# No sort by source: messages in edge order, equal sources summed per 512 edges and added to a cleared node table

### What does this kernel compute?

```python
# layer 0
filt = silu(attr @ Wf1 + bf1) @ Wf2 + bf2          # (25000, 256)
msg = x[dst] * filt
agg = segment_sum(msg, src, 50000)
h = silu(agg @ Wu1 + bu1) @ Wu2 + bu2              # every node
x1 = layernorm(x + x + batchnorm(h))               # mean and variance over the nodes
# layer 1
e = relu((x1[dst] - x1[src]) @ theta_w.T + theta_b + x1[src] @ phi_w.T + phi_b)
out = layernorm(x1 + where(isfinite(m := segment_max(e, dst, 50000)), m, 0))
```

### Which lines change?

- `sorted0`, `d_sorted` and the sort by source are gone. Two node tables are cleared at the start: `agg_tab` (50560 rows of 260 floats, 52.6 MB) and `d_tab` (50000 x 256 floats, 51.2 MB).
- Message stage, edge order: filter row times gathered x; TensorE multiplies a 0/1 matrix "same source, not later" with the 260-wide message rows (column 256 counts), so the last edge of each source in a tile holds the sum. An indirect DMA with add puts it into `agg_tab`; other rows go to dump rows.
- Update stage, edge order: indirect gather of the `agg_tab` row of every edge's source, node MLP, indirect scatter of d into `d_tab`. The batch norm's sums weigh each edge by 1/count.
- Node stage: dense load of `d_tab`; the scaling by bn_scale moves from VectorE to GpSimd; the memset and the indirect gathers go.
- Layer 1 is the same work, with the edge indices in columns made once; GpSimd's loops are unrolled. The filter's first product uses float32 in place of split bfloat16.

```diff
-        sorted0 = nc.dram_tensor("sorted0", (EP + 1, W0), F32).ap()
-        d_sorted = nc.dram_tensor("d_sorted", (EP, D), F32).ap()
+        agg_tab = nc.dram_tensor("agg_tab", (TAB, W0), F32).ap()
+        d_tab = nc.dram_tensor("d_tab", (N, D), F32).ap()
...
         @block.sync
+            sp.wait_ge(s_zero_tile, 1)
+            for c in range(NZ_A):
+                sp.dma_start(agg_tab.rearrange("n w -> (n w)").rearrange("(k p c) -> k p c", p=P, c=ZERO_A)[c],
+                             zero_tile[:, 0:ZERO_A]).then_inc(s_zero[0], 16)
+            for c in range(NZ_D):
+                sp.dma_start(d_tab.rearrange("n w -> (n w)").rearrange("(k p c) -> k p c", p=P, c=ZERO_D)[c],
+                             zero_tile[:, 0:ZERO_D]).then_inc(s_zero[1], 16)
...
         @block.gpsimd
+            def add_rows(t):
+                pool.wait_ge(m["sum"], SUB * (t + 1))
+                pool.wait_ge(m["target"], t + 1)
+                if t == 0:
+                    pool.wait_ge(s_zero[0], 16 * NZ_A)
+                else:
+                    pool.wait_ge(m["added"], 16 * SUB * t)
+                for g in range(SUB):
+                    pool.indirect_dma_start(
+                        out=agg_tab, out_offset=bass.IndirectOffsetOnAxis(
+                            ap=target[:, SUB * t + g:SUB * t + g + 1].bitcast(U32), axis=0),
+                        in_=rows_sum[:, t % AS, g, :], in_offset=None, compute_op=ALU.add).then_inc(m["added"], 16)
...
+            for c in range(NT + 4):
+                if c < NT:
+                    gather_x(c)
+                if c >= 4:
+                    add_rows(c - 4)
...
+            def scatter_d(t):
+                pool.wait_ge(u["d"], 2 * (t + 1))
+                if t == 0:
+                    pool.wait_ge(s_zero[1], 16 * NZ_D)
+                else:
+                    pool.wait_ge(u_out[(t - 1) % DS], 16 * SUB * ((t - 1) // DS + 1))
...
+            pool.wait_ge(m["added"], 16 * SUB * NT)
+            for c in range(NT + 4):
+                if c < NT:
+                    gather_agg(c)
+                if c >= 4:
+                    scatter_d(c - 4)
+            pool.wait_ge(s_bn, 6)
+            for t in range(NN + 1):
...
+                pool.tensor_tensor(dr, dr, bn_scale[0:rows, :].rearrange("p (a d) -> p a d", a=1).to_broadcast([rows, r, D]),
+                                   ALU.mult).then_inc(nd["scaled"], 1)
...
         @block.tensor
+            def sum_equal(t):
+                s = t.slot(2)
+                pe.wait_ge(m["done"], t.n + 1)
+                pe.wait_ge(m["same"], t.n + 1)
+                for i in range(SUB):
+                    wait(pe, m["sum"], SUB * t.n + i - 1)
+                    for j in range(i + 1):
+                        mm = pe.matmul(sum_bank[i % 2][:, 0:W0], same[:, s, j, i * P:(i + 1) * P], msg[:, s, j, :],
+                                       start=(j == 0), stop=(j == i))
+                    mm.then_inc(m["sum_bank"], 1)
...
+            pipeline(pe, NT, 4, [(1, filter_in), (2, filter_out), (3, sum_equal), (0, attr_rows), (0, src_rows)])
...
+            pipeline(pe, NT, 4, [(2, update_in), (1, agg_columns), (3, update_out)])
...
         @block.vector
+                for g in range(SUB):
+                    mm = dve.scalar_tensor_tensor(
+                        out=same[:, s, g, g * P:TE], in0=src_row[:, s, g * P:TE], scalar=src_cols[:, t.slot(IS), g:g + 1],
+                        in1=from_here[:, 0:TE - g * P], op0=ALU.is_equal, op1=ALU.mult, accum_out=n_later[:, s, g:g + 1])
+                mm.then_inc(m["same"], 1)
```

More of the change, by code:

```diff
@@ L98, in build @@
     assert N <= PAD_KEY < LO * LO and KC == 2 and D == LO
[L99 to L103, removed]
+    HALF = COLS // 2
+    FULL_ROWS = E // P
+    REST = E - FULL_ROWS * P
+    assert COLS % 2 == 0 and HALF <= P and HALF < FULL_ROWS == COLS - 1
+    W0 = D + 4
+    W1 = 4 + G
+    DUMP = N + 1
+    ZERO_A, ZERO_D = 4108, 4000
+    TAB = 50560
+    assert TAB >= DUMP + TE and TAB * W0 % (P * ZERO_A) == 0 and N * D % (P * ZERO_D) == 0
+    NZ_A, NZ_D = TAB * W0 // (P * ZERO_A), N * D // (P * ZERO_D)
+    EARLY = 8
     R = 5
@@ L108, in build @@
     AHEAD = SLOTS - 1
-    NR = NN * R + (TAIL > 0)
-    assert 0 < TAIL <= P and NR <= KC * D
+    assert 0 < TAIL <= P
     ctx = ExitStack()
@@ L225, in build @@
-        d_rows, sq = (layer_all[:, 2 * i * KC * TE:2 * (i + 1) * KC * TE].rearrange("p (s g d) -> p s g d", s=2, g=SUB)
-                      for i in range(2, 4))
+        dst_node = sb("dst_node", [P, COLS], I32)
+        src_node = sb("src_node", [P, COLS], I32)
+        src_slot = sb("src_slot", [P, COLS], I32)
+        src_rel = sb("src_rel", [P, COLS])
+        is_edge = sb("is_edge", [P, COLS])
+        goes_on = sb("goes_on", [P, COLS], BF16)
+        tail_f = sb("tail_f", [P, COLS])
+        tail_i = sb("tail_i", [P, COLS], I32)
@@ L271, in build @@
[L271 to L280, removed]
@@ L281, in build @@
-        l1 = layer_sems(1, ("same_bank", "same_row", "xt_bank", "xt", "xt2_bank", "xt2", "e_bank", "e",
-                            "best", "best_bank", "sum", "stats", "moments", "spread", "sd", "inv", "neg", "rows",
-                            "tails", "tail_step", "ends"))
+        s_h0_used = sem("shift_made")
+        s_pad_row = sem("pad_row_written")
+        s_zero_tile = sem("zeros_set")
+        s_zero = [sem("agg_tab_cleared"), sem("d_tab_cleared")]
+        s_order = sem("order_step")
@@ new lines, in build @@
+        s_order_pe = sem("inversions_summed")
+        s_reload = sem("sorted_edges_loaded")
+        s_edges = sem("edge_columns_ready")
+        so = {k: sem(f"{k}1") for k in (
+            "split", "parts_c", "hot_c", "counted", "prefix", "offset", "base_in", "parts_s", "hot_s",
+            "high_bank", "high_ready", "ready", "tab_hi_ready", "tab_ready", "added", "looked_up",
+            "place_found", "place_ready", "pay_ready")}
+        so["scattered"] = [sem(f"scattered1_{i}") for i in range(2)]
@@ L284, in build @@
+        l1 = {k: sem(f"{k}1") for k in ("same_bank", "same_row", "xt_bank", "xt", "xt2_bank", "xt2", "e_bank", "e",
+                                        "best", "best_bank", "sum", "stats", "moments", "spread", "sd", "inv", "neg", "rows")}
+        l1_in = [sem(f"gathered1_{i}") for i in range(2)]
+        l1_out = [sem(f"rows_stored1_{i}") for i in range(2)]
+        s_shared = sem("upd_share_of_edges")
         s_sum = sem("column_sums")
+        s_var = sem("variance_ready")
         s_bn = sem("batch_norm_step")
@@ L286, in build @@
         s_bn_sd = sem("batch_norm_sd")
-        nd = {k: sem(f"node_{k}") for k in ("index", "cleared", "z", "stats", "moments", "spread", "sd",
-                                            "inv", "neg", "rows")}
+        nd = {k: sem(f"node_{k}") for k in ("scaled", "z", "stats", "moments", "spread", "sd", "inv", "neg", "rows")}
         nd_in = [sem(f"node_in_{i}") for i in range(SLOTS)]
-        nd_gathered = [sem(f"node_gathered_{i}") for i in range(SLOTS)]
+        nd_d_in = [sem(f"node_d_in_{i}") for i in range(SLOTS)]
@@ L385, in _ @@
-            pipeline(sp, NT, 4, [(0, load_edges(0, l0))])
+            for k, (arr, first) in enumerate(((dst, 0), (src, 0), (dst, 1))):
+                end = E - first
+                whole = (end // P) * P
+                sp.dma_start(key_rows[0:HALF, k, 0, :],
+                             arr[first:first + HALF * P].rearrange("(j p) -> j p", p=P)).then_inc(s_key_in, 16)
+                sp.dma_start(key_rows[0:FULL_ROWS - HALF, k, 1, :],
+                             arr[first + HALF * P:first + whole].rearrange("(j p) -> j p", p=P)).then_inc(s_key_in, 16)
+                sp.dma_start(key_rows[FULL_ROWS - HALF:FULL_ROWS - HALF + 1, k, 1, 0:end - whole],
+                             arr[first + whole:E].rearrange("(j p) -> j p", j=1)).then_inc(s_key_in, 16)
@@ L482, in gather @@
-            def gather(idx, table, to, done):
+            def gather(idx, first, table, to, done):
                 for g in range(SUB):
@@ new lines, in gather1, with scatter_tails @@
+            def gather1(t):
+                s = t % 2
+                if t >= 2:
+                    pool.wait_ge(l1["xt_bank"], 2 * (t - 1))
+                if t >= 4:
+                    pool.wait_ge(l1["sum"], 2 * (t - 3))
+                gather(src_node, SUB * t, x1_tab, x1_src[:, s], l1_in[s])
+                gather(dst_node, SUB * t, x1_tab, x1_dst[:, t % 4], l1_in[s])
+            def scatter_tails(t):
+                s = t % 2
+                pool.wait_ge(l1["rows"], t + 1)
+                for g in range(SUB):
+                    pool.indirect_dma_start(
+                        out=out, out_offset=bass.IndirectOffsetOnAxis(
+                            ap=tail_i[:, SUB * t + g:SUB * t + g + 1].bitcast(U32), axis=0),
+                        in_=o_rows[:, s, g, :], in_offset=None, bounds_check=N - 1,
```

(158 more changed lines are left out.)

877 lines of the change are left out of this document (347 added, 530 removed).

### Where does the old version spend its time?

One profiled execution on the slowest core, in us unless ns is written; L12 is line 12 of the kernel. 1 busy time (PEld: TensorE's weight loads), 2 busy tenths in 40 slices (PEclk: granted clock), 3 DMA queues, 4 the chain that ended last, 5 costly groups with the idle time before them and its releaser, 6 DMA issues.

```text
span 2648.5 us, 32095 instructions
## 1 busy us (share of the span) xinstructions
PE 1471.9 (56%) x7243; PEld 1037.4 (39%) x7291; DVE 1817.5 (69%) x5263; ACT 1028.4 (39%) x2142; POOL 1739.5 (66%) x1773
## 2 busy tenths in 40 slices
PE   3699999968888882000000000003777777777774
PEld 2588888745555551000000000002444444444442
DVE  6999999958888887776776777771544444444443
ACT  0033323224433442455455554553333333333332
POOL 2167777744444435777777777764777777777774
PEclk9999999979999996555555555556888888888887
DMA  1011111166556551666666666664222333333331
GB/s 48 32 63 66 64 64 64 70 166 172 170 169 179 170 187 62 216 225 234 215 233 234 221 229 225 224 214 126 71 78 82 85 85 89 87 91 90 91 90 53
DMA packets 233869, 353.22 MB, mean 133 GB/s; under 512 B 108403, under 2 KB 166790, under 8 KB 233698
## 3 DMA queue, kind: packets, MB, share of 16 engines
q0 software_dynamic: 65808, 141.45, 17.3%
q10 hardware_dynamic: 48528, 128.10, 12.5%
q1 hardware_dynamic: 119490, 83.20, 12.2%
HBM read 210.72 MB, written 180.54 MB: 148 GB/s over the span
## 4 chain that ended last, share of the span: by engine, by line
PE 36%; issue 19%; DVE 17%; DMA 12%; POOL 11%; ACT 3%; DVEq 1%; SPq 1%; POOLq 0%; ACTq 0%
PE bank L715 6%; DMA layer_all<-d_sorted,node_i 6%; PE bank L626 6%; PE bank L773 4%; PE bank L775 4%; POOL layer_all L520 4%; DMA node_x_all<-x_tab,ends_i 4%; PE bank L754 2%; DVE stats L1241 2%; POOL gathered_all L484 2%; POOL out_dram L493 2%; DVE gathered_all L1147 2%; DVE layer_all L1159 2%; PE bank L726 2%; PE bank L760 2%
## 5 line engine op out<-in xcount | busy, mean ns | idle before, releaser
L520 POOL DMA_INDIRECT layer_all<-d_sorted,node_i x391 | 511.5, 1308 | 163.7 <-issue 93.5
L754 PE MATMUL bank<-ident,gathered_all 128*128 128x128 f32 x392 | 96.2, 427 | 905.2 <-DMA node_x_all<-x_tab,ends_i 905.2
L754 PEld LDWEIGHTS bank<-ident,gathered_all 128*128 128x128 f32 x392 | 77.1, 223 | 919.0 <-DMA node_x_all<-x_tab,ends_i 819.9
L484 POOL DMA_INDIRECT gathered_all<-in_x_dram,ends_i x196 | 196.7, 1004 | 249.5 <-DVE ends_i L1101 196.6
L1315 DVE TENSOR_TENSOR_SCAN layer_all<-same_row,layer_all 128x512 f32<-128x512 f32 x98 | 125.8, 1285 | 284.0 <-ACT layer_all L939 284.0
L484 POOL DMA_INDIRECT node_x_all<-x_tab,ends_i x196 | 243.9, 1244 | 59.7 <-issue 53.0
L476 POOL DMA_INDIRECT sorted<-pay_t,place_i x196 | 193.2, 986 | 88.6 <-issue 83.2
L1222 DVE TENSOR_TENSOR layer_all<-layer_all,bn_scale 128x1280 f32<-128x1280 f32 (+1 forms) x79 | 116.8, 1478 | 196.0 <-DMA layer_all<-d_sorted,node_i 196.0
L484 POOL DMA_INDIRECT gathered_all<-x_tab,ends_i x196 | 188.5, 962 | 93.6 <-issue 62.0
L493 POOL DMA_INDIRECT out_dram<-layer_all,tail_i x196 | 198.2, 1011 | 76.7 <-issue 60.4
L773 PE MATMUL bank<-h_xt,w_dst 128*128 128x512 f32 x392 | 212.8, 626 | 0.0
(11 more groups left out here) (171 smaller groups left out, 3950.1 us busy)
## 6 DMA issues: line engine op xcount, KB each, us to landing
node_x_all<-in_x_dram SPq DMA_DIRECT2D x78, 640.0 KB, 4.0
x_tab<-layer_all ACTq DMA_DIRECT2D x78, 640.0 KB, 3.0
out_dram<-node_x_all ACTq DMA_DIRECT2D x78, 640.0 KB, 4.3
edge<-sorted SPq DMA_DIRECT2D x49, 520.0 KB, 4.3
d_sorted<-layer_all ACTq DMA_DIRECT2D x49, 512.0 KB, 4.7
layer_all<-d_sorted,node_i POOLq DMA_INDIRECT x391, 3.0
sorted<-pay_t,place_i POOLq DMA_INDIRECT x196, 2.5
gathered_all<-in_x_dram,ends_i POOLq DMA_INDIRECT x196, 2.8
```

The source lines that it names most:

```text
L484: pool.indirect_dma_start(out=to[:, g, :], out_offset=None, in_=table, in_offset=bass.IndirectOffsetOnAxis(ap=idx[g], axis=0)).then_inc(do ...
L520: pool.indirect_dma_start(out=node_d[0:rows, s, j, :], out_offset=None, in_=d_sorted, in_offset=bass.IndirectOffsetOnAxis(ap=node_i[0:rows ...
L754: mm = pe.transpose(bank[1 + c][:, g * P:(g + 1) * P], gathered[:, s, g, c * P:(c + 1) * P], ident[:, :])
```

### What were the times without the change?

| | us |
|---|---|
| kernel before, median | 2659.79 |
| span of the profiled execution | 2648.5 |
| sort by source with filter rows | about 0 to 560 |
| layer 0 | about 560 to 1060 |
| batch norm and node stage | about 1060 to 1810 |
| layer 1 | about 1810 to 2648 |

### What was expected?

GpSimd's issue of indirect DMAs was taken to bound layer 1 before (806 of 838 us). Start 155, messages 520, updates 520, batch norm and hand-overs 30, node stage 610 and layer 1 805 sum to 2640 us; 8 in 10 between 2490 and 2830.

### Faster or slower?

New time over old: 1.2224, so slower.

The kernel after takes 3246.52 us (median of 4, 3241.13 to 3257.38) against 2658.51 us before: ratio 1.2224, 95% interval 1.2195 to 1.2254. It is 588 us slower. The profiled execution spans 3239.0 us, against 2648.5.

A forecast was written before the change was run, and what follows sets the result against it.

The forecast's parts named there:

- before the first add: Start of the kernel: the first adding scatter waits until 52.6 MB are cleared, at about 155 us.
- from there to the end of the message stage: Message stage after the first add: 11.5 us for some 45 tiles still to do, 520 us.
- updates: Update stage of layer 0: 10.6 us a tile by 49 tiles, 520 us.
- batch norm and hand-overs: Between the edge work of layer 0 and the node stage: adds 30 us.
- node stage: Dense node stage: 259 us of stores and 330 of loads, about 610 us with gaps, 130 less than before.
- layer 1: Layer 1: still 12 indirect DMAs a tile, fewer small VectorE steps may shorten them a little, 805 us.
- two full engines rarely overlap perfectly: 11.5 us: Message tile: GpSimd's indirect DMAs make 10.4 us, TensorE needs about as much, so 11.5 us a tile.
- TensorE's load: TensorE's work in a message tile: transposes and products estimated from instruction times, about as much as GpSimd's 10.4 us.
- The strongest way to the slow side: Message stage: adds landing 3 us later than four gathers' 5.2 us cost 150 us, kernel 2790 us; no separate chance.
- Start: Clearing before the first add: 52.6 MB at 396 GB/s, the stores' rate for busy engines, 133 us.

### Why was the prediction wrong?

It forecast 2640 us, 0.7% faster, and the kernel took 3246.5, 22% slower. The forecast sum and the profiled kernel, term by term: before the first add 155 against 272 (+117); from there to the end of the message stage 520 against 900 (+380); updates 520 against 534 (+14); batch norm and hand-overs 30 against 5 (-25); node stage 610 against 670 (+60); layer 1 805 against 858 (+53). That is 599 us, the whole gap to the span of 3239.0.

**The main cause of the measured slowdown** is an ordering ring between VectorE and TensorE in the new message stage: it is half of the 588 us, and the largest part of the edge work's 656 us more that a run isolates. VectorE made the small copies that TensorE's next transposes need as the fourth of its five steps, behind work that waits for the end of TensorE's sums. TensorE idled 3.6 us a tile, its granted clock fell to 0.50 after it, and a tile took 18.6 us. With those copies moved to the front alone, the kernel took 2955.0 us, 292 us less; the stage's tiles went at 12.7 us and the clock stayed at 1.00. The rest, about 297 us over the kernel before, no run takes apart. The profiled execution of the reordered kernel spans 2956.4 us, 308 over the kernel before. Its edge work ends at about 1425 us against 1050: the first add starts at 268.9 us, the message tiles go on to 888, and the updates take another 537. Batch norm, node stage and layer 1 take 67 us less than before. The message and update stages issue 784 indirect DMAs where the sort and layer 0 issued 392.

**Step that failed: "two full engines rarely overlap perfectly: 11.5 us".** The prediction added up each engine's work in a message tile, 10.4 us for GpSimd and as much for TensorE, and put a small margin on the larger sum. A tile took 18.6 us. What was missed is the order in which the engines take their steps and which buffer each step waits for, which stood in the diff. That a stage goes at the pace of its busiest engine does not hold here: TensorE was the busiest with 744 of 940 us, much of it at the lower clock, and GpSimd was busy 511. The sums were short as well, by less. GpSimd needs 12.7 us, as measured with VectorE's copies moved to the front, since its adding DMA was priced like a gather at 0.96 us and took 1.56; TensorE needs 11.9 us, as measured with the adds turned into writes too. From these paces the 380 us are, by estimate, 283 for the ring (5.9 us over 48 steps), 58 for the short sum (1.2 us over 48) and 35 for the number of tiles (45 forecast, 48 steps run), 376 together. The Trainium skill, page "TensorE: Matmul & The Clock Gate", section "HAM oscillation — how this bites in real kernels", describes a matmul loop in which TensorE waits for a DMA in every round and so starts every round at the lower clock, and names restructuring the loop so that TensorE stays busy as the remedy. The trace agrees, with VectorE in the place of the DMA: the clock was 0.50 in the first product behind the wait and 1.00 without it.

**TensorE's load was near by luck.** The prediction counted one instruction per float32 product and took the mean time of one in the kernel before: eight products of 256 columns at 0.38 us, 3.0 us. The row that it read has 784 instructions for 49 tiles, 16 for the 8 products of a tile, so each product is two. But the instructions overlap, and at the full clock the 16 took 3.7 us together, 0.23 each. The two errors nearly cancelled. The whole of TensorE's tile was forecast at 10.4 us and needs 11.9.

**The strongest way to the slow side was the wrong one.** The prediction named an adding DMA that lands late and holds up the next tile's adds, with 150 us. The add landed in 3.9 us at the median, inside the 5.2 us that four gathers cover. With the add turned into a write alone, the kernel took 3241.6 us, no change that can be told. It is dearer in another place: GpSimd is busy 1.56 us (median) for one in place of 0.96, which costs about 40 us once VectorE's copies come first (2955.0 us with the add, 2915.2 in one run with the write).

**Start.** 133 us for clearing 52.6 MB was right (132 us measured, with the loads out of its way). The step missed that the loads of the first tiles share the DMA engines with it: ScalarE's attribute load stood 165.7 us at its issue behind the clears, and the stage could not turn before 232 us. With the loads put ahead of the clearing and nothing else changed the kernel took 3154.7 us (one run), 92 us less; with VectorE's copies moved to the front as well, the same step gave 23 us (2932.0, one run), as the first adds then ran beside the second table's clearing and landed after 24.7 us. The Trainium skill, page "DMA: Bandwidth & Descriptors", section "Issuing engines are not separate DMA queues", says that DMAs started by different engines run on the same 16 DMA engines and interleave. The trace agrees on the sharing. The Trainium skill calls the time to initiate a DMA, in the same section, usually small relative to the DMA itself; here it was 165.7 us for a load of 320 KB, and the measurement decides.

**Node stage.** The direction was right: with a dense load in place of gathers the stage went from 744 to 670 us. That is 74 less, where 130 were forecast. The transfers were not the miss: 79% of 670 us is 529 us of busy DMA engines, below the forecast 590. The gaps were, 141 us where the prediction allowed 20. GpSimd's new multiply takes 3.10 us a tile, and VectorE did it in 1.48:

```profile
L1222 DVE TENSOR_TENSOR layer_all<-layer_all,bn_scale 128x1280 f32<-128x1280 f32 (+1 forms) x79 | 116.8, 1478 | 196.0 <-DMA layer_all<-d_sorted,node_i 196.0
```

It mostly waited for the load of d, and it hardly relieved VectorE, which is busy 7.0 us a tile after (556.8 us for 79 tiles) against 7.2 before (538.6 us for some 75): its multiply is gone, but some of its small steps are longer, one on 128x5 elements 0.77 us in the mean in place of 0.16. The chain of waits is spread over issue (28.8%), loads of d (16.7%), stores (14.4%) and VectorE, and no run here isolates a cause.

**Layer 1.** Fewer small VectorE steps were to save some 30 us. They saved nothing: GpSimd's 12 indirect DMAs a tile hold it, with busy time 649.7 us against 630.6 for the same three groups before. The stage took 16 us longer, 858 against the forecast 805.

### What carries over to other kernels?

When a stage is laid out over engines that run in order, first walk one tile round the engines: for each step, which earlier step of which tile it waits for, and what stands in front of it in its own engine's list. A sum per engine is only a lower bound, and a small copy that feeds the next tile belongs at the front of the list. Large background transfers at the start belong behind the loads that the first tiles need, and a stage whose steps wait for landings should not run beside them.

### What did the runs show of the hardware?

- An indirect DMA of 128 rows of 1040 bytes keeps GpSimd busy 0.96 us as a write and 1.56 us with an add in the DMA, and lands after 2.5 and 3.9 us.
- Beside a clearing that fills the DMA engines (404 GB/s) the same adding DMA landed after 24.7 us, and beside one (401 GB/s) a load with 80-byte pieces took 165.7 us to issue in place of 17.3.
- TensorE idled 3.6 us in every message tile, and the first product behind it ran at a granted clock of 0.50 in 3.70 us; without the idling it ran at 1.00 in 1.90.
- GpSimd multiplies 128x1280 float32 in 3.10 us; VectorE took 1.48.
